# Two transformer layers in one kernel: other PSUM banks and waits for the first chunk's weight products, another order of GpSimd's and VectorE's work, expert sums block by block

## What was changed

Weight products of the first chunk: units G to G + 3 go to banks 6, 7, 6 and gate_bank(3) in place of 7, 7, 7 and gate_bank(3), and wait for what frees those banks; the wait for the third low part moves behind them. Half of the query weights' low part (query_weights_low(0)) goes ahead of gelu_outer(3) on VectorE. In layer1(0) the waits for prepared weights move from ahead of the router's product to where each weight is first used; VectorE's last_block_weights goes behind the splits of x and gets a semaphore of its own. GpSimd: in chunks with c = 1 diagonal_max(0, 0) goes from ahead of the last turning step to behind it, and in all chunks row_scales of the next chunk goes behind joined_max(0, 0) and diagonal_max(1, 1). VectorE: in the first head's step of chunks with c = 0 the third and fourth row maxima of head 1 come together in unit 1. The experts' down sum goes by blocks m on the outside, each with its own wait, in place of tokens outside and one wait for all six blocks.

```diff
--- before.py
+++ after.py
@@ -228,6 +228,7 @@
         prep_hi = sem("prep_hi")
         prep_lo = sem("prep_lo")
         prep_small = sem("prep_small")
+        last_block_split = sem("last_block_split")
         prep_link = sem("prep_link")
         wq_hi = sem("wq_hi")
         wq_lo = sem("wq_lo")
@@ -297,7 +298,7 @@
         def prep_bank(i):
             if i < WD:
                 return ps[:, 0:2, :].rearrange("p b n -> p (b n)")
-            return ps[:, (7 if i < G + 3 else gate_bank(3)) if i >= G else (i - WD) % 2, :]
+            return ps[:, (6, 7, 6, gate_bank(3))[i - G] if i >= G else (i - WD) % 2, :]
 
         def wd_blocks(j):
             return [(2 * j + a, FM[2 * j + a][1]) for a in range(2)]
@@ -506,7 +507,7 @@
                     cs = cos[:, TPC * c + t, :].unsqueeze(1).broadcast_to([128, 4, 64])
                     if i >= 2:
                         pool.wait_ge(S["qr_ready"], u - 1)
-                    if i == (15 if c else 12):
+                    if not c and i == 12:
                         diagonal_max(0, 0)
                     pool.wait_ge(S["qn_ready"], u + 1)
                     nc.gpsimd.tensor_tensor(qr1[:, i % 2], qtok[:, i % 4, :, 64:128], cs, ALU.mult) \
@@ -516,11 +517,13 @@
                     nc.gpsimd.tensor_tensor(qtok[:, i % 4, :, 64:128], qr1[:, i % 2], qr2[:, i % 2], ALU.add) \
                         .then_inc(S["qr_ready"], 1)
 
-                if n + 1 < B * NC:
-                    row_scales(n + 1, 0)
+                if c:
+                    diagonal_max(0, 0)
                 pool.wait_ge(S["qt_ready"], n * 16 + 16)
                 joined_max(0, 0)
                 diagonal_max(1, 1)
+                if n + 1 < B * NC:
+                    row_scales(n + 1, 0)
                 step(1, 1)
                 with pool.Fori(1, H // 2 - 1) as hp:
                     step(hp * 2, 0)
@@ -996,9 +999,10 @@
                 gelu_inner(3)
                 prep(WD + 2)
                 gelu_outer(2)
+                if prev is None:
+                    query_weights_low(0)
                 gelu_outer(3)
                 if prev is None:
-                    query_weights_low(0)
                     query_weights_low(1)
                 dve.wait_ge(S["y1_ready"], n + 1)
 
@@ -1034,20 +1038,20 @@
                 for g in range(2):
                     r, at = slice(64 * g, 64 * g + 64), slice(64 * g, 64 * g + REST)
                     linked(v.tensor_copy(BRH[r, at], r_bgu[r, FULL:DFF]))
-                    v.tensor_tensor(BRL[r, at], r_bgu[r, FULL:DFF], BRH[r, at], ALU.subtract).then_inc(prep_small, 1)
-                v.tensor_copy(ADH[64:64 + REST, NM - 1, :], r_ad[0:REST, NM - 1, :]).then_inc(prep_small, 1)
-                v.tensor_copy(BDH[64:128, :], r_bd[0:64, :]).then_inc(prep_small, 1)
+                    v.tensor_tensor(BRL[r, at], r_bgu[r, FULL:DFF], BRH[r, at], ALU.subtract).then_inc(last_block_split, 1)
+                v.tensor_copy(ADH[64:64 + REST, NM - 1, :], r_ad[0:REST, NM - 1, :]).then_inc(last_block_split, 1)
+                v.tensor_copy(BDH[64:128, :], r_bd[0:64, :]).then_inc(last_block_split, 1)
 
             def layer1(n):
                 b, c = n // NC, n % NC
-                if n == 0:
-                    last_block_weights()
                 for g in range(2):
                     dve.wait_ge(S["xnT_ready"], 2 * n + 1 + g)
                     ts = token_half(g)
                     linked(v.tensor_copy(XH[:, :, ts], xnT[:, :, ts]))
                     v.tensor_tensor(XL[:, :, ts], xnT[:, :, ts], XH[:, :, ts], ALU.subtract) \
                         .then_inc(S["xsplit_ready"], 1)
+                if n == 0:
+                    last_block_weights()
 
                 dve.wait_ge(S["th_ready"], n + 1)
                 linked(v.tensor_scalar(th, th, 1.0, 0.5, ALU.add, ALU.mult))
@@ -1206,9 +1210,12 @@
                 def step(h, par, pair=None, first=False, last=False):
 
                     for u in range(NU):
-                        if not last and not (first and u == 0):
-                            for j in units(u):
-                                row_max(h + 1, 1 - par, j)
+                        if first and not c:
+                            tiles = units(1) + units(2) if u == 1 else ()
+                        else:
+                            tiles = () if last or first and u == 0 else units(u)
+                        for j in tiles:
+                            row_max(h + 1, 1 - par, j)
                         if c and not last and u == NU - 2:
                             join_max(h + 1, 1 - par)
                         if pair is not None and not c and u == 2:
@@ -1327,8 +1334,13 @@
                     j = i - G
                     if j == 0:
                         pe.wait_ge(ld["late"], 48)
+                        pe.wait_ge(S["kvs_ready"], 1)
+                    elif j == 1:
+                        pe.wait_ge(S["ktl_ready"], 1)
+                    elif j == 2:
+                        pe.wait_ge(g_lo, 1)
                     else:
-                        pe.wait_ge(g_lo, j)
+                        pe.wait_ge(S["hf_ready"], 4)
                     for a in range(2):
                         for r in range(2):
                             h = 2 * (2 * j + a) + r
@@ -1518,9 +1530,6 @@
                 transposes(2 * n + 1)
                 if n == 0:
                     pe.wait_ge(ld["kva"], 48)
-                    pe.wait_ge(wq_lo, 4)
-                    pe.wait_ge(prep_lo, WQ)
-                    pe.wait_ge(prep_small, 9)
                 for t in range(TPC):
                     if t % 2 == 0:
                         pe.wait_ge(S["xnT_ready"], 2 * n + 1 + t // 2)
@@ -1528,6 +1537,8 @@
                         last = mm(token_major(4, t)[:, 0:136], xnT[:, k, t * 128:t * 128 + 128], ra[:, k, :],
                                   start=k == 0, stop=k == KD - 1)
                 last.then_inc(S["ra_ready"], 1)
+                if n == 0:
+                    pe.wait_ge(prep_small, 5)
                 for t in range(TPC):
                     if t % 2 == 0:
                         pe.wait_ge(S["xsplit_ready"], 2 * n + 1 + t // 2)
@@ -1563,7 +1574,12 @@
                                       [((BGH[r, m0:m0 + w], BGL[r, m0:m0 + w]), (ZH[r, :], ZL[r, :]))], start=False)
                     last.then_inc(S["m_ready"], 1)
 
+                if n == 0:
+                    pe.wait_ge(prep_lo, WQ)
                 gate_up(0)
+                if n == 0:
+                    pe.wait_ge(wq_lo, 4)
+                    pe.wait_ge(last_block_split, 4)
                 if n:
                     pe.wait_ge(S["out_added"], n * TPC)
                 gate_up(1, sides=(0,))
@@ -1586,13 +1602,10 @@
                         gate_up(m)
                     gate_up_experts(m)
                     if n == 0:
-                        if m == 2:
-                            pe.wait_ge(S["ktl_ready"], 1)
-                        if m == NM - 1:
-                            pe.wait_ge(S["hf_ready"], 4)
-                            pe.wait_ge(g_lo, 3)
                         prep_product(G + m - 2)
                 pe.wait_ge(S["ktl_ready"], n + 1)
+                if n == 0:
+                    pe.wait_ge(g_lo, 3)
 
                 def both_halves(dst, high_over_low, high_twice, low_over_zero, stop):
 
@@ -1612,13 +1625,16 @@
                                 both_halves(token_major(6, t), HH[:, m, tok], WDH[:, m, :], WDL[:, m, :], stop=False)
 
                 down((0, 1, 2))
-                pe.wait_ge(S["hs_ready"], n * NM + NM)
-                for t in range(TPC):
-                    tok = slice(t * 128, t * 128 + 128)
-                    split3(ps[:, 1, t * 64:t * 64 + 64], [((HH[:, m, tok], HL[:, m, tok]), (ADH[:, m, :], ADL[:, m, :]))
-                                                          for m in range(NM - 1)], stop=False)
-                    last = both_halves(ps[:, 1, t * 64:t * 64 + 64], HH[:, NM - 1, tok],
-                                       ADH[:, NM - 1, :], ADL[:, NM - 1, :], stop=True)
+                pe.wait_ge(S["hf_ready"], n * NM + NM - 1)
+                for m in range(NM):
+                    pe.wait_ge(S["hs_ready"], n * NM + m + 1)
+                    for t in range(TPC):
+                        tok, dst = slice(t * 128, t * 128 + 128), ps[:, 1, t * 64:t * 64 + 64]
+                        if m < NM - 1:
+                            split3(dst, [((HH[:, m, tok], HL[:, m, tok]), (ADH[:, m, :], ADL[:, m, :]))],
+                                   start=m == 0 and t == 0, stop=False)
+                        else:
+                            last = both_halves(dst, HH[:, m, tok], ADH[:, m, :], ADL[:, m, :], stop=t == TPC - 1)
                 last.then_inc(S["z_ready"], 1)
                 down((3,))
                 pe.wait_ge(S["zw_ready"], n + 1)
```

## What the kernel has to compute

```python
kvc = x @ wkv_a
kv_latent = rms_norm(kvc[..., :KVR], kv_norm_w)
...
att = jnp.einsum('bhqd,bhkd->bhqk', qf, k) * scale
att = att + causal[None, None]
att = jax.nn.softmax(att.astype(jnp.float32), axis=-1).astype(x.dtype)
...
gate = x @ W_gate + _lora(x, sA_gate, sB_gate, scale) + _expert_lora(x, A_gate, B_gate, w, scale)
up = x @ W_up + _lora(x, sA_up, sB_up, scale) + _expert_lora(x, A_up, B_up, w, scale)
hidden = jax.nn.silu(gate) * up
out = hidden @ W_down + _lora(hidden, sA_down, sB_down, scale) + _expert_lora(hidden, A_down, B_down, w, scale)
```

## Where the time went without the edit

| | before |
|---|---|
| time, median of 3 runs | 972.88 us (972.56 to 976.32) |
| the profiled execution, its own time | 972.65 us |
| its span | 970.9 us |
| TensorE matmuls (PE) busy | 920.1 us, 95% |
| VectorE (DVE) busy | 771.4 us, 79% |
| ScalarE (ACT) busy | 558.4 us, 58% |
| GpSimd (POOL) busy | 293.2 us, 30% |
| chain of work that ended last | PE 79%, DVE 12%, ACT 4%, issue 2%, POOL 1% |

### Profiler output for the unedited kernel

One profiled execution on the slowest core, in us unless ns is written; L12 is line 12 of the kernel. 1 busy time (PEld: TensorE's weight loads), 2 busy tenths in 40 slices (PEclk: granted clock), 3 DMA queues, 4 the chain that ended last, 5 costly groups with the idle time before them and its releaser, 6 DMA issues.

```text
span 970.9 us, 24589 instructions
## 1 busy us (share of the span) xinstructions
PE 920.1 (95%) x9018; PEld 614.6 (63%) x9018; DVE 771.4 (79%) x1650; ACT 558.4 (58%) x1122; POOL 293.2 (30%) x378
## 2 busy tenths in 40 slices
PE   4988899998999989999999999999999999999998
PEld 1476376776666656666665756677664656766666
DVE  5966758888785889989978867888878579999993
ACT  1451436776422567778774235777542357787783
POOL 1521047552010832222310006756000372322221
PEclk9987999999999999999999999999999999999999
DMA  9522000000010000000000100000000000000000
GB/s 335 180 70 83 1 1 1 2 0 1 1 44 1 1 2 1 0 0 0 0 2 1 45 1 1 2 1 1 1 1 22 1 1 2 1 0 0 0 1 22
DMA packets 12581, 20.18 MB, mean 21 GB/s; under 512 B 1708, under 2 KB 10908, under 8 KB 12004
## 3 DMA queue, kind: packets, MB, share of 16 engines
q1 hardware_dynamic: 11716, 17.84, 5.3%
q10 hardware_dynamic: 800, 1.45, 0.4%
HBM read 17.19 MB, written 2.10 MB: 20 GB/s over the span
## 4 chain that ended last, share of the span: by engine, by line
PE 79%; DVE 12%; ACT 4%; issue 2%; POOL 1%; DMA 0%; ACTq 0%; POOLq 0%; DVEq 0%
PE ps L1693 6%; PE ps L1342 6%; PE ps L1344 6%; PE ps L1343 6%; PE ps L1713 6%; PE ps L1715 6%; PE ps L1714 6%; PE ps L1732 5%; PE ps L1750 3%; PE ps L1749 3%; PE ps L1751 3%; PE ps L1657 3%; PE ps L1429 3%; PE ps L1469 2%; DVE arena L1101 2%
## 5 line engine op out<-in xcount | busy, mean ns | idle before, releaser
L725 ACT ACTIVATE arena<-ps 128x512 bf16<-128x512 f32 (+1 forms) x352 | 183.3, 521 | 87.6 <-PE ps L1732 71.5
L1179 DVE TENSOR_REDUCE pm<-ps 128x1 f32<-128x512 f32 (+3 forms) x384 | 206.1, 550 | 23.8 <-PE ps L1693 14.8
L1193 DVE TENSOR_TENSOR arena<-ps,arena 128x512 bf16<-128x512 f32 (+1 forms) x352 | 204.1, 589 | 23.7 <-ACT ps L726 21.8
L726 ACT ACTIVATE ps<-ps 128x512 f32<-128x512 f32 (+1 forms) x352 | 182.8, 519 | 0.0
L1749 PE MATMUL ps<-LAT,arena 128*128 128x65 bf16 x1152 | 141.6, 193 | 2.7 <-DVE arena L1193 2.4
L1750 PE MATMUL ps<-LAT,arena 128*128 128x64 bf16 x1152 | 142.3, 195 | 0.0
L1751 PE MATMUL ps<-LAT,arena 128*128 128x65 bf16 x1152 | 140.7, 191 | 0.0
L1713 PE MATMUL ps<-arena,KTH 128*128 (+4 forms) x384 | 125.0, 326 | 0.7 <-DVE arena L1155 0.6
L1714 PE MATMUL ps<-arena,KTH 128*128 (+4 forms) x384 | 125.0, 326 | 0.0
L1715 PE MATMUL ps<-arena,KTL 128*128 (+4 forms) x384 | 123.4, 326 | 0.0
L1749 PEld LDWEIGHTS ps<-LAT,arena 128*128 128x128 bf16 x1152 | 109.0, 96 | 17.6 <-DVE arena L1193 3.6
(11 more groups left out here) (268 smaller groups left out, 2182.0 us busy)
## 6 DMA issues: line engine op xcount, KB each, us to landing
xg<-x_dram SPq DMA_DIRECT2D x4, 512.0 KB, 5.1
arena<-wg_dram SPq DMA_DIRECT2D x1, 2048.0 KB, 13.1
arena<-wqT_dram SPq DMA_DIRECT2D x1, 2048.0 KB, 10.7
arena<-wo_dram SPq DMA_DIRECT2D x1, 2048.0 KB, 9.2
out_dram<-xg SPq DMA_DIRECT2D x4, 512.0 KB, 2.9
arena<-wgu_dram SPq DMA_DIRECT2D x1, 1376.0 KB, 13.1
const<-const_dram ACTq DMA_DIRECT2D x1, 1088.0 KB, 11.6
arena<-wl_dram SPq DMA_DIRECT2D x1, 1024.0 KB, 16.2
```

The source lines that it names most:

```text
L725: nc.scalar.activation(PH[:, p, cols], s, ACT.Exp)
L726: nc.scalar.activation(s, s, ACT.Exp).then_inc(S["ph_ready"], 1)
L1179: v.tensor_reduce(pm[:, par, at:at + 1], ps[:, bank, 0:w], AX.X, ALU.max, negate=True) \
L1193: v.tensor_tensor(PL[:, p, cols], ps[:, score_bank(c, u), cols], PH[:, p, cols], ALU.subtract) \
```

## A guess before measuring

TensorE, busy 920.1 of 970.9 us, was taken to bound the kernel, so only its idle time could be gained. Counted parts sum to 11.5 us, less some 2 us leaves 9.5: 963.4 us, between 959 and 968.5.

## Measured

Faster: a run takes 1.7% less time than it did.

| | before | after |
|---|---|---|
| time, median | 973.17 us (972.56 to 976.32, 4 runs) | 956.14 us (954.31 to 958.61, 4 runs) |
| ratio after to before | | 0.9826, 95% interval 0.9804 to 0.9849 |
| span of the profiled execution | 970.9 us | 955.0 us |
| mean granted TensorE clock in it (1 is full speed) | 0.989 | 0.996 |

A forecast was written before the change was run, and what follows sets the result against it.

The forecast's parts named there:

- the first two terms: First chunk: moving half the query weights' low part, 2.2 us counted, and the earlier router's product, 1.2 us counted.
- the wait for the query weights: L1324: moving half of their low part ahead removes 2.4 us; nothing else bounds that product; 2.2 us counted.
- the router's product: Stands 1.9 us behind VectorE's last block weights, not needed; earlier start moves work into a slow clock stretch; 1.2 us counted.
- The prediction's way to a slower kernel: Earlier starts leave some 30 us more work at 1.2 GHz, costing 15 us, ending at 978 us; slower by over 0.5%: 0.03.
- The banks of the output weights' products: From L1335: other banks take 1.6 and 2.5 us; VectorE's order still paces the stage; 3.0 of 4.1 us counted.
- GpSimd's order: L1657: maxima behind the last turning step free 3.8 us, but less_max may wait for a later block; 2.4 us counted.
- The expert sums: L1342: block by block they cover 2.2 us of waits in three chunks; 1.9 us counted.
- The maxima together: L1693: taking the row maxima together removes 1.5 us of waits; 0.8 us counted.
- The 2 us set aside for waits of later stages: Later stages with waits of their own may take back some 2 us of the counted 11.5 us.
- the reserve: The some 2 us that later stages with their own waits may take back, leaving 9.5 us of gain.

## Afterwards

### Why the prediction was wrong

The forecast was 963.4 us, between 959 and 968.5; measured were 956.14 us, below that range. The direction was right, the size was not: 9.5 us were forecast and 17.0 came.

**The main cause of the measured gain.** 10.3 of the 17.9 us that the traces differ by, counted from TensorE's first product, were gained in the first 87 us, where the two waits that the change takes away, 2.4 us for the low part of the query weights and 1.9 us ahead of the router's product for VectorE's last block weights, are only 4.3 us long. In the kernel before, the granted clock stood at 0.5 from 67 to 77 us and again from 84 to 91 us, behind those two waits: 16 products took 3.67 us in place of 1.90. With both waits left in the kernel before, and only filled with products without use, the time fell by 7.2 us (5.2 to 9.3); its trace shows 7.3 us less in this part of the program, and a clock that stays at 1.0. So about 7.3 us are the clock's and 3.0 us the waits' own. Another 7.7 us come from the parts that act in every chunk; put into the kernel before alone, these brought 6.7 us (4.9 to 8.6). The three together, 7.2, 3.0 and 6.7 us, make 16.9 of the 17.0 us.

**The step that failed: the sizes of the first two terms.** For the wait for the query weights 2.2 of its 2.4 us were counted, and nothing for the clock behind it. Their low part moved ahead on VectorE alone brought 6.1 us (4.0 to 8.4), though in the one execution of it that was traced, the slowest, the clock fell all the same. For the router's product 1.2 us were counted of a wait of 1.9: the profile's row with a clock of 0.62 over 82 to 91 us was read as a given property of that time, a slow stretch into which earlier work would move, so that it cut the gain. It was a consequence of the idle time ahead of it: with that wait filled, the router's product took 2.07 us in place of 3.97. In the two stages together 3.4 us were counted and 10.3 came. That row also covered only the second slow stretch; the first, 10 us long, was not looked at beside its wait of 2.4 us, though the clock line in the profile's page of the kernel before shows its third and fourth slices, 48.5 to 97 us, at 0.8 and 0.7:

```profile
PEclk9987999999999999999999999999999999999999
```

The prediction's way to a slower kernel, some 30 us more of work at the low clock, rested on the same reading of the clock; the mean granted clock rose from 0.989 to 0.996 instead.

That the clock fell behind waits, and stayed up where they were filled, is in line with the Trainium skill, "TensorE: Matmul & The Clock Gate", Part 1, which says that "the default state is throttled, and activity releases the throttle". The fall without a wait was seen too, and its cause stays open. The section "Terms" of the same page of the Trainium skill puts the penalty at about the throttled time times one minus the granted share; for the 10 and 7 us at half clock that would be an estimate of 8.5 us, and filling the waits gave 7.3 us by the trace; TensorE stood idle for a part of the slow time of the kernel before.

**The banks of the output weights' products: 3.0 us counted, none came.** The stage from the turning of the experts' weighted inputs to that of their sums takes 31.87 us before and 31.93 after, and with the old banks put back it takes 31.93 us too, at a time of 955.13 us against 956.14. The prediction named one reason, that VectorE paces the stage and that the third low part is awaited ahead of the down products, but took off only a quarter for it: that part came only 0.6 us sooner, and four waits of 4.1 us in all became one of 2.7 us. It left out the other, again the clock: with one product of 1.0 us moved ahead of the wait, 1.6 us were gained, and the clock's fall to 0.5 for 3.4 us behind the wait took 1.7 us back (8.89 us in place of 7.23 for the same products).

**GpSimd's order: 2.4 us counted, 3.9 came,** 1.95 and 1.94 us in the two chunks with c = 1. The prediction took off 1.4 of 3.8 us, since a block of maxima lands about half a microsecond later in each, and TensorE's subtraction of the maxima (less_max) might wait for it. GpSimd's timeline of the second chunk, after:

```profile
332.48 1.04 POOL L471 TENSOR_TENSOR maxd<-identb,nm 128x512 bf16<-128x512 bf16 x1
```

The block ends at 333.52 us and less_max starts at 333.89 us, without a wait: TensorE is still at the exact scores when the block lands, and the later block cost nothing.

**The expert sums: 1.9 us counted.** They had 2.2 us of waits in three chunks. From the router's product to the turning of the experts' sums the second chunk takes 30.35 us in place of 31.25, and the third and fourth gain the same 0.9, 2.7 us in all; the waits that went explain 2.2 of them, the rest was not traced further. **The maxima together: 0.8 us counted, 0.9 us of their waits went.** The 2 us set aside for waits of later stages did not come back outside the first chunk. Against the 17.9 us of the traces the forecast of 9.5 misses 8.4: the first two waits with the clock behind them (+6.9), GpSimd's order and the expert sums (+2.3), the reserve that was not needed (+2), less the banks (-3). So part of the largest miss was hidden by the banks' miss the other way, by luck.

### What to carry to other kernels

A wait of TensorE of about 2 us in a busy stretch can cost more than twice its length, since the clock may fall behind it (here two waits of 4.3 us in all were worth 10.3): read the duration of the same product on both sides of each such wait before pricing it, and never take a low clock as a discount on removing the idle time ahead of it. Where such a wait can't be removed, products without use in it can hold the clock up: here two fillings gave 7.2 of 973 us with no wait removed. Before moving several short waits of one engine, look who paces the stage; if another engine does, they only gather into one longer wait, behind which the clock may fall.

### What the runs showed of the hardware that was not expected

- The clock is not the same in every execution of one program, and that makes most of the scatter: in 19 executions of the kernel before, the fastest (970.36 us) had a mean clock of 0.991 and the slowest (977.55 us) 0.986, and 0.005 of 970 us is 4.9 of the 7.2 us between them. With the first wait filled, nine of ten executions lay between 967.12 and 969.01 us.
- With the query weights' low part moved alone, the clock fell to 0.5 for 17 us (63 to 80 us) in one execution in which TensorE had no wait from 50.5 us on. What had run ahead of that was a mix of float32 products, some of which use only 8 of the 128 rows; in the kernel before the same products ran at a clock of 1.0 up to the wait. What sets the clock back there stays open; it was not isolated.
- A wait of 2.73 us, which itself came of removing four shorter ones, was followed by 3.4 us at the low clock, from 110 us of the kernel after on. Filling it was not tried.
